# State readout matmuls spread one by one among the tap and output-projection matmuls, on PSUM banks of their own

## The diff under test

Readouts leave the four shared banks: half 0 uses banks 4 and 5 in turn, half 1 banks 6 and 7, with semaphores of their own (`y_mm`, `y_out`). They are no longer issued four at a time between groups but one at a time within a group: after the matmul with index j = 9 and 14 of tap (2, 1), j = 4, 9 and 14 of taps (2, 2) to (2, 5), j = 2 and 5 of output tile 0 (the last two of half 0), and j = 2, 6, 10 and 14 of output tiles 1 to 4 (half 1). A readout waits for the fold of the readout two before it. VectorE's folds stand in the same new order. The statistics' first wait on these banks is now for the folds of the half.

```diff
@@ -55,12 +55,8 @@
 def read_groups():
     g = [("tap", k, i) for k in range(2) for i in range(NG)]
     g += [("tap", 2, 0), ("tap", 2, 1)]
-    for i in range(2, NG):
-        g += [("tap", 2, i)] + [("y", 0, t) for t in range(4 * i - 8, 4 * i - 4)]
-    g += [("out", 0, 0)]
-    for t in range(1, 5):
-        g += [("out", 0, t)] + [("y", 1, s) for s in range(4 * t - 4, 4 * t)]
-    g += [("out", 0, t) for t in range(5, 12)]
+    g += [("tap", 2, i) for i in range(2, NG)]
+    g += [("out", 0, t) for t in range(12)]
     g += [("out", 1, 0), ("out", 1, 1)]
     g += [("out", 0, t) for t in range(12, DT)]
     g += [("out", 1, t) for t in range(2, DT)]
@@ -93,6 +89,12 @@
 RG = {g: i for i, g in enumerate(read_groups())}
 OUT = {g[1:]: i for i, g in enumerate([g for g in read_groups() if g[0] == "out"])}
 OUT_SEQ = list(OUT)
+
+
+Y_IN_TAP = {1: {9: 0, 14: 1}}
+Y_IN_TAP.update({g: {4: 3 * g - 4, 9: 3 * g - 3, 14: 3 * g - 2} for g in range(2, NG)})
+Y_IN_OUT = {0: {2: 14, 5: 15}}
+Y_IN_OUT.update({t: {4 * i + 2: 4 * t - 4 + i for i in range(4)} for t in range(1, 5)})
 
 
 def tap_adds(k, g):
@@ -332,6 +334,7 @@
     pow_done, pack_act = sem("pow_done"), sem("pack_act")
     z_mm, sp_act, dr_vec = sem("z_mm"), sem("sp_act"), sem("dr_vec")
     grp_mm, grp_out = sem("grp_mm"), sem("grp_out")
+    y_mm, y_out = sem("y_mm"), sem("y_out")
     tap_done, ss_mm, ss_act = sem("tap_done"), sem("ss_mm"), sem("ss_act")
     sq_act, st_mm = sem("sq_act"), sem("st_mm")
     ch_mean, ch_act, ch_var = sem("ch_mean"), sem("ch_act"), sem("ch_var")
@@ -476,7 +479,7 @@
         e.wait_ge(grp_mm, RG[("tap", 2, 5)] + 1)
         for i in range(6):
             e.dma_start(out=WX[:, i * 2048:(i + 1) * 2048], in_=d_wout[8 + i]).then_inc(wx_in[i], 16)
-        e.wait_ge(grp_mm, RG[("y", 1, 15)] + 1)
+        e.wait_ge(y_mm, 32)
         ring_load(N_CW + R)
         for t in list(range(8)) + [14, 15]:
             e.wait_ge(grp_mm, RG[("out", 1, t)] + 1)
@@ -886,12 +889,12 @@
             e.tensor_add(out=dst, in0=ACC[:, 0:n], in1=TMPG[g % 2][:, 0:n]).then_inc(tap_done, 1)
 
         def y_state(w, t):
-            i = RG[("y", w, t)]
             c0 = PAD + 512 * w
-            e.wait_ge(grp_mm, i + 1)
+            e.wait_ge(y_mm, 16 * w + t + 1)
             e.scalar_tensor_tensor(out=XPj(t, c0, c0 + 512), in0=XPj(t, c0, c0 + 512),
-                                   scalar=DCOL[:, t:t + 1], in1=pb[i % 4][:, 0:512],
-                                   op0=ALU.mult, op1=ALU.add).then_inc(grp_out, 1)
+                                   scalar=DCOL[:, t:t + 1],
+                                   in1=pb[4 + 2 * w + t % 2][:, 0:512],
+                                   op0=ALU.mult, op1=ALU.add).then_inc(y_out, 1)
 
         def out_evict(w, t):
             i = RG[("out", w, t)]
@@ -944,16 +947,14 @@
             for g in range(NG):
                 tap(k, g)
         tap(2, 0)
-        tap(2, 1)
-        for g in range(2, NG):
+        for g in range(1, NG):
+            for t in Y_IN_TAP[g].values():
+                y_state(0, t)
             tap(2, g)
-            for t in range(4 * g - 8, 4 * g - 4):
-                y_state(0, t)
-        out_evict(0, 0)
-        for t in range(1, 5):
-            out_evict(0, t)
-            for s in range(4 * t - 4, 4 * t):
-                y_state(1, s)
+        for n in range(5):
+            for t in Y_IN_OUT[n].values():
+                y_state(1 if n else 0, t)
+            out_evict(0, n)
         for w, t in OUT_SEQ[5:18]:
             out_evict(w, t)
         e.wait_ge(ss_mm, 2)
@@ -1377,7 +1378,10 @@
             for j in range(DT):
                 m = e.matmul(p[:, 0:n], PACK(j, g), XPj(j, u0 - 8 * g, u1 - 8 * g),
                              start=j == 0, stop=j == DT - 1)
-            m.then_inc(grp_mm, 1)
+                if j == DT - 1:
+                    m.then_inc(grp_mm, 1)
+                if k == 2 and g > 0 and j in Y_IN_TAP[g]:
+                    y_state(0, Y_IN_TAP[g][j])
 
         def state_sum(w):
             e.wait_ge(tap_done, tap_adds(w + 1, 5))
@@ -1388,19 +1392,20 @@
                              ACCB[:, c0:c0 + 512], start=o == 0, stop=o == NO - 1)
             m.then_inc(ss_mm, 1)
 
-        def y_state(w, ts):
-            e.wait_ge(ss_act, w + 1)
-            for t in ts:
-                p = rg_bank(RG[("y", w, t)])
-                e.matmul(p[:, 0:512], RT(N_CW)[0:16, t * 128:(t + 1) * 128], SST[w],
-                         start=True, stop=True).then_inc(grp_mm, 1)
+        def y_state(w, t):
+            if t < 2:
+                e.wait_ge(ss_act, w + 1)
+                e.wait_ge(dr_vec, 4)
+            else:
+                e.wait_ge(y_out, 16 * w + t - 1)
+            e.matmul(pb[4 + 2 * w + t % 2][:, 0:512], RT(N_CW)[0:16, t * 128:(t + 1) * 128], SST[w],
+                     start=True, stop=True).then_inc(y_mm, 1)
 
         def out_stat(n):
             w, t = OUT_SEQ[n]
             bs, bq = STB[w]
             if t == 0:
-                e.wait_ge(dr_vec, 4)
-                e.wait_ge(ss_act, 2)
+                e.wait_ge(y_out, 16 * w + 16)
             e.wait_ge(grp_out, RG[("out", w, t)] + 1)
             e.matmul(pb[bs][:, 0:512], AVGB, YW(w, t), start=t == 0, stop=t == DT - 1)
             e.wait_ge(sq_act, n + 1)
@@ -1423,7 +1428,7 @@
             wout_wait(e, t)
             for j in range(DT):
                 if t == 0:
-                    e.wait_ge(grp_out, RG[("y", w, j)] + 1)
+                    e.wait_ge(y_out, 16 * w + j + 1)
                 if j == 8 and n >= 2 and n != 18 and n != 19:
                     out_stat(n - 2)
                 if j == 8 and w == 1 and 3 <= t <= 10:
@@ -1433,7 +1438,10 @@
                 m = e.matmul(p[:, 0:512], wt[:, j * 128:(j + 1) * 128],
                              XPj(j, PAD + 512 * w, PAD + 512 * w + 512),
                              start=j == 0, stop=j == DT - 1)
-            m.then_inc(grp_mm, 1)
+                if j == DT - 1:
+                    m.then_inc(grp_mm, 1)
+                if w == 0 and t < 5 and j in Y_IN_OUT[t]:
+                    y_state(1 if t else 0, Y_IN_OUT[t][j])
             if w == 1 and 3 <= t <= 9:
                 x1_stat(0, 2 * t - 5)
 
@@ -1443,16 +1451,13 @@
                 tap(k, g)
         tap(2, 0)
         state_sum(0)
-        tap(2, 1)
         ring_wait(e, N_CW)
-        for g in range(2, NG):
+        for g in range(1, NG):
             tap(2, g)
-            y_state(0, range(4 * g - 8, 4 * g - 4))
         out_proj(0, 0)
         state_sum(1)
         for t in range(1, 5):
             out_proj(0, t)
-            y_state(1, range(4 * t - 4, 4 * t))
         for w, t in OUT_SEQ[5:18]:
             out_proj(w, t)
         out_stat(16)
```

## The program it belongs to

```python
def attn(x):                                   # x is already layer-normed
    x_proj = x @ proj_in_w.T + proj_in_b
    delta = softplus(x_proj @ B_w.T)           # 16 states
    sigA = sigmoid(A)
    def step(h, inp):                          # h: 2048 x 16
        x_t, d_t = inp
        h = h * sigA + x_t[:, :, None] * d_t[:, None, :]
        y_t = h.sum(axis=1) @ C_w.T + D_param * x_t
        return h, y_t
    ...
    return y @ proj_out_w.T + proj_out_b + x
x = x + layernorm(attn(layernorm(x)))
x = x + layernorm(ffn(layernorm(x)))           # gate, up, down with int8 weights
```

## The kernel as it stood

| | us |
|---|---|
| median of 3 runs | 1626.78 (1625.35 to 1626.84) |
| profiled execution, its time | 1624.3 |
| span of its slowest core (core 0) | 1622.7 |
| spans of the eight cores | 1603.4 to 1622.7 |
| TensorE busy in the span | 1546.7 (95%) |
| VectorE busy in the span | 994.9 (61%) |

### Profiler output for the unedited kernel

How to read it: one execution, slowest core, us unless ns; L and a number is a source line. 1 busy time by engine, 2 the same in 40 slices (tenths; PEclk the granted TensorE clock), 3 DMA queues, 4 the chain that set the end, 5 groups by cost and what they waited for, 6 DMA issues and landing times.

```text
span 1622.7 us, 24199 instructions; the slowest of 8 cores (1603.4 to 1622.7 us)
## 1 busy us (share of the span) xinstructions
PE 1546.7 (95%) x7656; PEld 751.7 (46%) x7656; DVE 994.9 (61%) x1789; ACT 391.6 (24%) x696; POOL 145.2 (9%) x260
## 2 busy tenths in 40 slices
PE   4899999999999999999999999999999999999974
PEld 2456643444444444444444444444444444444663
DVE  5451254288655776556776777676777766664665
ACT  2333101143312222112222111222221122223331
POOL 1010000000111010010010010000100100101021
PEclk8999989999999999999999999999999999999988
DMA  8544214153633223453222478232247842236188
GB/s 226 108 79 81 51 28 64 27 182 121 211 137 130 79 80 124 160 182 104 79 97 86 130 264 255 104 105 79 78 133 251 261 134 79 94 103 208 52 151 149
DMA packets 81689, 205.45 MB, mean 127 GB/s; under 512 B 6160, under 2 KB 21904, under 8 KB 81568
## 3 DMA queue, kind: packets, MB, share of 16 engines
q0 software_dynamic: 40080, 133.78, 29.6%
q1 hardware_dynamic: 40624, 69.74, 13.6%
q10 hardware_dynamic: 864, 0.39, 0.1%
HBM read 124.78 MB, written 41.94 MB: 103 GB/s over the span
## 4 chain that ended last, share of the span: by engine, by line
PE 89%; DMA 5%; DVE 2%; issue 2%; ACT 1%; DVEq 0%; SPq 0%; ACTq 0%; POOLq 0%
PE pb L1523 60%; PE pb L1479 7%; PE pb L1339 6%; PE pb L1433 6%; PE pb L1588 5%; PE pb L1378 3%; DMA XNF<-y_part 2%; DMA XT<-xT 2%; DMA RING<-w_in_t 1%; PE pb L1327 1%; PE pb L1364 0%; PE pb L1416 0%; PE pb L1395 0%; DVE XP L892 0%; PE pb L1407 0%
## 5 line engine op out<-in xcount | busy, mean ns | idle before, releaser
L1523 PE MATMUL pb<-XF,GSUM 128*128 128x512 bf16 x1344 | 299.9, 379 | 1.8 <-DVE SN L1101 1.8
L1523 PE MATMUL pb<-FUS,GSUM 128*128 128x512 bf16 x960 | 212.1, 379 | 0.0
L1523 PE MATMUL pb<-XN,GSUM 128*128 128x512 bf16 x896 | 211.7, 379 | 0.1
L1523 PEld LDWEIGHTS pb<-XF,GSUM 128*128 128x128 bf16 x1344 | 131.4, 98 | 160.6 <-issue 2.3
L1523 PE MATMUL pb<-XF,RING 128*128 128x512 bf16 x896 | 203.2, 379 | 1.4 <-DVE FUS L989 1.4
L724 ACT COPY SN<-pb 128x512 f32<-128x512 f32 x80 | 46.9, 586 | 468.0 <-PE pb L1523 468.0
L1523 PEld LDWEIGHTS pb<-FUS,GSUM 128*128 128x128 bf16 x960 | 93.9, 98 | 113.3
L461 POOL DMA_DIRECT2D RING<-wgu_q x144 | 75.9, 532 | 746.5 <-PE pb L1523 295.2
L1523 PEld LDWEIGHTS pb<-XF,RING 128*128 128x128 bf16 x896 | 87.6, 98 | 107.3 <-issue 1.9
L1523 PEld LDWEIGHTS pb<-XN,GSUM 128*128 128x128 bf16 x896 | 87.6, 98 | 106.0 <-issue 0.5
L1479 PE MATMUL pb<-XN,RING 128*128 128x512 bf16 x512 | 112.5, 379 | 1.8 <-DVE FR L989 1.2
(11 more groups left out here) (162 smaller groups left out, 1853.0 us busy)
## 6 DMA issues: line engine op xcount, KB each, us to landing
RING<-wgu_q POOLq DMA_DIRECT2D x144, 512.0 KB, 4.3
RING<-wd_q POOLq DMA_DIRECT2D x56, 512.0 KB, 4.6
y_part<-XNF SPq DMA_DIRECT2D x24, 1024.0 KB, 5.9
XNF<-y_part SPq DMA_DIRECT2D x16, 1024.0 KB, 7.0
RING<-w_in_t POOLq DMA_DIRECT2D x16, 512.0 KB, 12.9
out_xT<-XT SPq DMA_DIRECT2D x16, 512.0 KB, 4.0
XT<-xT SPq DMA_DIRECT2D x8, 720.0 KB, 16.9
RING<-w_out_t POOLq DMA_DIRECT2D x10, 512.0 KB, 5.0
```

The costliest lines, as they stand in the source:

```text
L1523: m = e.matmul(pb[bank][:, 0:512], wt[:, p * 128:(p + 1) * 128], rhs(u, f, p), start=start and p == 0, stop=stop and p == 7, skip_group_ch ...
```

## Timing with the edit

Faster: a run takes 0.53% less time than it did.

| | before | after |
|---|---|---|
| median, us | 1625.71 (5 runs) | 1618.41 (5 runs) |
| ratio, 95% interval | | 0.9947 (0.993 to 0.9964) |
| span of the profiled execution's slowest core, us | 1622.7 (core 0) | 1616.9 (core 3) |

A forecast was written before the change was run, and what follows sets the result against it. TensorE, held up by its own ordering, was taken as the bound; on core 0 waits 6.1, tails 1.9 and clock 6 less 5.6 for shape changes gave about 8 us. Forecast: 1619 us, between 1614 and 1625.

The forecast's parts named there:

- The waits: TensorE standing for VectorE's folds between taps and at output tiles: 12 waits, 6.1 us idle, removed by the change.
- matmul tails: At each of the 12 TensorE waits a matmul's tail is exposed (0.37 us long, pace 0.22 us), about 1.9 us more.
- The clock: Granted clock from 214 to 246 us, 0.79 on core 0 and 0.89 on core 1; full clock returns about 6 and 3 us.
- The price: Unhidden weight loads of another tile shape on TensorE: 0.1 us a change, 56 changes added, 5.6 us lost.
- The way to a slower kernel that the prediction named: 16-to-128-row changes drain the array 0.4 us each, thin readouts keep the clock down; about 1632 us, slower 0.09.
- The prediction's sum: Net gain: on core 0, 6.1 + 1.9 + 6 - 5.6, about 8 us; on core 1 about 5 us.
- VectorE keeps up: Among the taps, three folds of 0.75 us plus a tap's product and sum, some 3.2 us, against TensorE's 3.5 us.
- Most of it reaches the end: Later transfers hang on TensorE's progress, so most of the gain of about 8 us (core 0) reaches the kernel's end.

## Review

### Why the prediction was right, and which of its terms was mis-sized

**The main cause.** The kernel became 7.3 us faster because TensorE no longer stands still for PSUM banks that VectorE has yet to read, and because without these idle spells it keeps its full clock through the last taps (groups of sixteen matmuls of 343 columns) and the first output tile. Before, the readouts (matmuls of 16 rows, `y_state`) came in batches of four on the banks that taps and output tiles use, and the next group stood until VectorE had folded the batch's first readout into XP. The stretch around the change, from the first matmul of tap (2, 1) to the first matmul of the feed-forward block, took 166.2 to 169.3 us on the eight cores before and 159.8 us on every core after. With a wait for VectorE put back ahead of three taps and the first output tile, and the readouts left spread, the granted clock fell on six cores of eight, that stretch took 165.2 to 174.7 us and the gain was gone (1627.0 us, beside 1623.7 for the kernel before). With the first half's readouts in batches again but on four banks of their own, the granted clock was 1.00 on all cores, the stretch 158.3 us and the time 1614.1 us, so the batches themselves were not the trouble.

**The waits: right.** The prediction took 6.1 us of idle time and 1.9 us of matmul tails from the trace before. After the change TensorE does not wait for VectorE on any core from tap (2, 1) to the last of the spread readouts. The four waits put back cost 1.36 us each on the cores that kept their clock, for 1.17 to 1.28 us of idle time shown: a matmul's tail of some 0.16 us was rightly added to each wait.

**The clock: right in kind and size.** It was put at 6 us on core 0 and 3 us on core 1. Before, the granted clock from 214 to 246 us was 0.79 and 0.89 there; after, it was 1.00 on all eight cores. On core 0 two taps took 4.13 and 3.65 us instead of 2.51, one batch 1.88 instead of 1.28 and the first output tile 6.25 instead of 3.63, 6.0 us in all and about as much as the idle time of all waits together; on core 1 two taps took 4.17 and 3.89 us, 3.0 us in all. The Trainium skill (the page "TensorE: Matmul & The Clock Gate", section "A second HAM failure mode: psum-queue depth-cycling") tells of a kernel in which short idle spells between groups of matmuls that go round the PSUM banks make the clock swing between its two levels. The traces here agree: with spells of about 1 us the granted clock was 0.79 and 0.89, without them 1.00.

**The price: right.** A change of tile shape was put at 0.1 us and measures 0.105 us, the same into the 16-row shape and back; by that size the 56 more of them cost 5.9 us where 5.6 had been said. The way to a slower kernel that the prediction named, 0.4 us of drain for each change back and thin readouts that keep the clock down, did not come. The Trainium skill (the page "TensorEngine Tiling (Array Packing)", section "Key Properties") says that a change of the tiling mode drains TensorE. The direction agrees: the next weight load waits 0.23 to 0.29 us in the trace, but 0.105 us is all that is lost here. Whether 16-row weights are another mode in that sense no run shows.

**What was mis-sized: the gain of a batch.** The prediction's sum gave 8 us for core 0 and 5 us for core 1; the stretch gained 8.9 and 6.6. It left out a wait within the batches of the first half. The fourth readout of a batch needed the bank of the tap just finished, so it waited for VectorE's product as well: a batch of four took 1.27 us, with four banks of its own 1.03 us. That is 0.24 us a batch, about 1 us for four. With it the sum on core 0 is 6.1 + 1.9 + 6 - 5.9 + 1.0, about 9.1. Core 1 had a longer wait ahead of the first output tile besides (1.19 us, where core 0 had 0.58); with both its sum is 6.7 + 1.9 + 3 - 5.9 + 1.0, about 6.7. TensorE's timeline before the change, first a batch on core 0, then that tile on core 1:

```profile
218.91 1.27 PE L1395 MATMUL pb<-SST,RING 16*128 16x512 bf16 x4
```

```profile
240.45 3.61 PE L1433 MATMUL pb<-XP,RING 128*128 128x512 bf16 x16 [1.19 <-DVE XP L892]
```

**VectorE keeps up: right, but narrowly.** For one tap and three folds 3.2 us of VectorE's time were set against 3.5 us of TensorE's; measured were 3.61 us for TensorE and 0.41 us of idle time on VectorE. With four folds to a tap, in batches on four banks, VectorE needed 3.75 us beside 3.41 us of TensorE and became the limit.

**Where the gain sits.** Nearly all of it, 5.7 to 8.8 us, comes from the half whose readouts stand among the taps. Among the output tiles the waits (0.65 us a batch) and the changes of shape almost cancel, and 0.7 us is left.

**Most of it reaches the end: right in size, the reason not tested.** The prediction said so because later transfers hang on TensorE's progress. The stretch gave 7.8 us on average over the cores and the time 7.3 us, and up to the end of the large matmul stage no core lost any of it again. That the transfers are the reason was not shown.

**What stays open.** The waits stand in the same four places on all cores, yet with them put back the clock fell on six cores and held on two. What decides this for a core was not shown. The spans of cores in one execution of the changed kernel still differ by 16.6 us (1600.3 to 1616.9), and that lies outside this stretch: between the slowest and the fastest core 2.6 us lie ahead of it and 14.0 us behind the large matmul stage.

### What to carry to other kernels

When a matmul group waits about a microsecond for its PSUM bank again and again, count the clock as well as the wait: read the granted clock of that stretch, and compare the same group of matmuls behind one wait and the next. Give short groups banks of their own first; spread them only if there are too few banks for a batch, since each change of tile shape costs about 0.1 us here. Before spreading or batching, set the other engine's work for one round beside TensorE's: 3.2 us beside 3.6 left room, 3.75 us beside 3.41 did not.

### What the hardware showed that was not expected

Idle spells of 1.2 us, one every 5 us or so, brought the granted clock down on six cores of eight, for very different times: on one core the time of five tap matmuls went from 0.91 to 1.62 us at the first wait and came back only some 20 us later, and the matmuls behind the fourth wait slowed down again; on two cores the clock never fell. A stretch that takes 165.2 us by its waits alone so became anything up to 174.7 us. And the change of tile shape costs the same 0.105 us in both directions, although the load for 16 rows brings an eighth of the weights.
